# Planned hand-overs of a Macaron block with a selective scan: one margin for each half chunk of scans

**Trace summary.** One profiled execution on the slowest core, in us unless ns is written; L12 is line 12 of the kernel. 1 busy time (PEld: TensorE's weight loads), 2 busy tenths in 40 slices (PEclk: granted clock), 3 DMA queues, 4 the chain that ended last, 5 costly groups with the idle time before them and its releaser, 6 DMA issues. The chain is left out here.

```text
span 2810.7 us, 38179 instructions
## 1 busy us (share of the span) xinstructions
PE 2386.1 (85%) x12266; PEld 1957.2 (70%) x12266; DVE 2461.3 (88%) x3115; ACT 1758.4 (63%) x2995; POOL 2278.1 (81%) x1387
## 2 busy tenths in 40 slices
PE   6779789798678998899988998889988886699968
PEld 5567677577466887677766786677767765478747
DVE  5649998897988999999989998999989988999973
ACT  5466677766657666676657766566657757465531
POOL 2267779979977999699987999789996999888842
PEclk9889899899779999999988999999999987599979
DMA  7655745847566478856687467845778387366624
GB/s 262 232 196 170 250 151 180 300 142 257 186 211 230 137 234 275 310 164 217 220 276 285 145 225 274 317 154 180 242 258 275 128 305 259 101 218 215 218 96 139
DMA packets 293952, 606.66 MB, mean 216 GB/s; under 512 B 23024, under 2 KB 23792, under 8 KB 293744
## 3 DMA queue, kind: packets, MB, share of 16 engines
q1 hardware_dynamic: 293744, 604.13, 63.8%
HBM read 451.47 MB, written 152.57 MB: 215 GB/s over the span
## 5 line engine op out<-in xcount | busy, mean ns | idle before, releaser
L1956 POOL TENSOR_TENSOR sbuf<-dus,bring 128x1024 f32<-128x1024 f32 x512 | 1219.0, 2395 | 162.1 <-PE pt L1428 82.1
L1581 ACT ACTIVATE pa<-dls,cst 128x512 f32<-128x512 f32 x1024 | 699.0, 690 | 515.7 <-DVE sbuf L1756 508.9
L1428 PE MATMUL pt<-ident,sbuf 128*128 128x128 f32 x4096 | 665.7, 300 | 188.6 <-DVE sbuf L1756 60.3
L1428 PEld LDWEIGHTS pt<-ident,sbuf 128*128 128x128 f32 x4096 | 538.1, 154 | 325.9 <-DVE sbuf L1756 92.9
L1347 PE MATMUL pm<-xT,wring 128*128 128x512 f32 x2816 | 711.9, 400 | 18.7 <-DVE xT L1639 6.9
L1756 DVE TENSOR_TENSOR_SCAN sbuf<-pa,carry,sbuf 128x512 f32<-128x512 f32 x512 | 635.1, 1268 | 17.4 <-ACT pa L1581 13.9
L1756 DVE TENSOR_TENSOR_SCAN sbuf<-pa,sbuf 128x512 f32<-128x512 f32 x512 | 606.0, 1207 | 42.0 <-POOL sbuf L1956 24.1
L1359 PE MATMUL pm<-wring,act 128*128 128x512 f32 x2176 | 589.3, 413 | 29.7 <-DVE hd L1684 12.5
L1347 PEld LDWEIGHTS pm<-xT,wring 128*128 128x128 f32 x2816 | 518.1, 190 | 120.7 <-issue 19.4
L1767 DVE SCALAR_TENSOR_TENSOR acc<-pt,cT,acc 128x512 f32<-128x512 f32 x768 | 547.1, 737 | 59.4 <-PE pt L1428 51.9
L1359 PEld LDWEIGHTS pm<-wring,act 128*128 128x128 f32 x2176 | 403.5, 194 | 118.7 <-DVE hd L1684 16.2
(11 more groups left out here) (142 smaller groups left out, 2272.2 us busy)
## 6 DMA issues: line engine op xcount, KB each, us to landing
wring<-wsp SPq DMA_DIRECT2D x408, 512.0 KB, 4.5
bring<-b_d SPq DMA_DIRECT2D x256, 256.0 KB, 3.9
xn_d<-tb SPq DMA_DIRECT2D x24, 1024.0 KB, 9.9
xnb<-xn_d SPq DMA_DIRECT2D x19, 1024.0 KB, 6.9
x_d<-tb SPq DMA_DIRECT2D x16, 1024.0 KB, 5.8
u_d<-hd SPq DMA_DIRECT2D x64, 256.0 KB, 6.8
sg_d<-hd SPq DMA_DIRECT2D x64, 256.0 KB, 4.9
tb<-x_d SPq DMA_DIRECT2D x16, 1024.0 KB, 8.5
```

Source lines behind the costliest of these rows:

```text
L1428: ins = e.matmul(pt[u.pt[tt]][:, k * P:(k + 1) * P], sbuf[:, u.s3, k, tt * P:(tt + 1) * P], ident[:, :], is_transpose=True, start=True, st ...
L1581: e.activation(pa[k % 2][:, :], dls[:, k, :], ACT.Exp, scale=col(C_A + (4 * u.ig + k) * N + u.n)).then_inc(S.a_exp, 1)
L1956: e.tensor_tensor(sbuf[:, u.s3, h * m:(h + 1) * m, :], dus[:, h * m:(h + 1) * m, :], bring[:, u.s2:u.s2 + 1, :].broadcast_to([P, m, TC]), ...
```

**Timings so far.**

- median of 3 runs: 2806.15 us (2800.7 to 2809.84)
- the profiled execution: 2812.57 us
- span of its profile: 2810.7 us
- PE busy: 2386.1 us, 85%
- VectorE (DVE) busy: 2461.3 us, 88%
- ScalarE (ACT) busy: 1758.4 us, 63%
- GpSimd (POOL) busy: 2278.1 us, 81%
- mean granted clock of TensorE: 0.912
- moved by DMA: 606.66 MB, mean 216 GB/s

**Task.**

```python
x = x + 0.5 * ffn(layernorm(x))        # 512 -> 1408 (gate, up), silu(g) * u, -> 512
x = x + attn(layernorm(x))
x = x + 0.5 * ffn(layernorm(x))

# attn: I = 1024 channels, N = 16 states, L = 1024 steps, 4 sequences
h, gate = split(einsum('blh,oh->bol', x, W_in), 2)
h = silu(conv4(h) + conv_b)
ts, Bm, Cm = split(einsum('bil,oi->blo', h, Wx), [128, 144]); each rms-normed
delta = softplus(einsum('blr,ir->bil', ts, Wdt) + dt_bias)
def step(s, inp):
    dA = exp(d_t[..., None] * A)
    s = dA * s + d_t[..., None] * B_t[:, None, :] * u_t[..., None]
    return s, einsum('bin,bn->bi', s, C_t)
y = (scan(step) + D * u) * silu(gate)
out = einsum('bil,hi->blh', y, Wout)
```

**Change tried.** The one `MARGIN` becomes a table of 17 values. Entry 0 holds until the first scan is planned, entry 1 while the first 64 scans are being planned, and so on to entry 16 for the last 64; at the time of a decision the entry is chosen by the number of scans planned so far, and it holds for all engines. The spare time of PE's transposes (`("pe", "t")`) goes from 0.4 to 0.3 us. No instruction, tile or semaphore is changed.

```diff
-SPARE = {("pe", "t"): 0.4, ("act", "t"): 0.0, ("pool", "t"): 0.0, ("act", "s"): 0.0, ("pool", "s"): 0.0}
-MARGIN = 0.12
+SPARE = {("pe", "t"): 0.3, ("act", "t"): 0.0, ("pool", "t"): 0.0, ("act", "s"): 0.0, ("pool", "s"): 0.0}
+
+MARGIN = (0.12, 0.12, 0.03, 0.12, 0.3, 0.15, 0.24, 0.12, 0.06, 0.3, 0.12, 0.18, 0.3, 0.24, 0.09, 0.0, 0.24)
...
-        self.table, self.switched, self.dma = None, 0.0, 0.0
+        self.table, self.switched, self.dma, self.scans = None, 0.0, 0.0, 0
...
-            best = None
+            best, margin = None, MARGIN[min((self.scans + 63) // 64, 16)]
...
-                    spare = 0.0 if eng == "sp" or name == "z" else SPARE.get((eng, name), MARGIN)
+                    spare = 0.0 if eng == "sp" or name == "z" else SPARE.get((eng, name), margin)
...
             out[eng].append(name)
+            self.scans += (eng, name) == ("dve", "s")
```

**Effect.** Change in run time: -0.45%.

| | before | after |
|---|---|---|
| median of 7 runs | 2806.8 us (2799.74 to 2810.52) | 2792.9 us (2791.53 to 2795.58) |
| the profiled execution | 2812.57 us | 2795.58 us |
| span of its profile | 2810.7 us | 2793.8 us |
| VectorE idle in the span | 349.4 us | 335.6 us |
| mean granted clock of TensorE | 0.912 | 0.921 |

The ratio after to before is 0.9955, with a 95% interval of 0.9942 to 0.9968: faster by 0.45%, 13.9 us by the medians. The profile before is of an execution longer than any of its seven timed ones, and the profile after is of the longest of its seven, so the spans of the two profiles lie 16.9 us apart, more than the medians.

What follows compares the result with a forecast made beforehand. VectorE, busy for 88% of the span, was taken as the tightest engine. From 2806 us, 16 us of its waits go and 2 us of PE waiting for scans come back: 2792 us, range 2764 to 2820 us.

Steps and rivals of the forecast that it cites:

- only idle time and TensorE's clock can move, and VectorE's idle time is what to count: Whole kernel: only instruction order changes, so busy time stays; VectorE, the tightest engine, has 349 us idle.
- a sixth of four hand-overs in the middle goes, 16 us of 97.9: 300 to 2300 us: of VectorE's 97.9 us waiting for PE, ACT and POOL, about a sixth, 16 us, goes.
- the end is filling and draining, which the margins touch little: First 300 and last 511 us: VectorE's 187 us idle taken as pipeline filling and draining, touched little by margins.
- 2 us come back as PE waiting for scans, since its transposes are planned closer behind them: PE's transposes, planned with 0.3 in place of 0.4 us, follow scans more closely: 2 us of PE waiting added.
- the clock: 2300 to 2500 us: TensorE granted 0.72; a denser order could lift it, but VectorE is at 90%, so nothing counted.
- The other side: Whole order: rough planner times make it as good as random, giving 2824 us; slower by over 0.3% given 0.21.
- one bad hand-over: At a stage's end: a wait like VectorE's 17.8 us on the down product near the end comes once more.

**Why the prediction was right in sum, and which step of it failed.**

**The cause.** The change compiles another order of the same instructions, and in that order VectorE stands idle 13.8 us less (335.6 against 349.4 us) with 3.1 us less busy time; by these 16.9 us the two profiles differ, and the medians by 13.9 us (2806.8 to 2792.9 us). The idle time went in the second half of the work: between the scans 704 and 832 of 1024 VectorE was idle 19.0 us and not 28.5, and between 832 and 896 it was idle 14.7 us and not 17.8. Which hand-overs of the new order did it is open. No part of the change brings the gain by itself: PE's spare time of 0.3 us alone made the kernel 0.20% slower, the table without it 0.65% slower, the second half of the table without the first 0.67% slower, and the same 16 values dealt to other half chunks 0.45% and 1.72% slower. Only the first half of the table with the 0.3 kept a part of the gain, 0.20%. The table is thus a pick among many orders, and five of the six others tried were slower than the kernel before. The planner, the routine that works out the order with estimated durations before the launch, ends 14.9 us sooner for the change, where the chip gave 13.9. That number could be had from the kernels' code, and the prediction didn't use it.

**Right: only idle time and TensorE's clock can move, and VectorE's idle time is what to count.** The instruction counts are the same; VectorE's busy time moved by 3.1 us. In eight kernels it stays between 2457.2 and 2461.3 us, while its idle time runs from 335.6 to 381.8 us and the time with it. In the Trainium skill, "Trainium Architecture — The Big Picture", section "Inside one NeuronCore", it is stated that each engine has its own instruction stream and meets the others only through semaphores. The traces agree: in the slowest order VectorE's stream stood for 24.0 us until PE's product was there.

**Failed: a sixth of four hand-overs in the middle goes, 16 us of 97.9.** The prediction took a sixth off VectorE's waits for PE's transposes, ACT's exponentials, POOL's products and ACT's tanh. The size of the sum was met (2792 forecast, 2792.9 measured) by a step that did not happen as it was put. Between 300 and 2300 us these four waits went from 97.9 to 102.3 us, and all idle time there from 162.7 to only 159.8. What shrank is spread thinly over many kinds of waits, and it can't be seen in windows fixed in time. At scan 832 of 1024, which both kernels reach at 2284 and 2285 us, VectorE had been idle 246.1 us instead of 257.1, and had 12.2 us more of the other threads' work behind it. The next 64 scans, which run with what is left of that work, took 126.7 us in place of 143.9. The share of a sixth had no source; an eighth or a tenth would have been as well founded, so the close hit is luck.

**Failed: the end is filling and draining, which the margins touch little.** From 2300 us on VectorE's idle time fell from 91.1 to 82.2 us, the largest part of the gain when both are cut at fixed times. The step failed for the stretch up to scan 896, which is reached at 2427.9 us before and 2411.9 us after. From there on it held: both kernels take the same time, 383.1 and 382.1 us, with VectorE idle 74.5 and 74.8 us.

**Failed: 2 us come back as PE waiting for scans, since its transposes are planned closer behind them.** PE's waits for scans grew by 25.6 us (60.3 to 85.9), far over the 2 us, and the kernel was still faster. And the reason was wrong: with PE's 0.3 us alone these waits were 55.2 us, less than before, while the 0.3 us with the first half of the table had 82.7. PE is idle 15% of the span; what it waits for at a scan costs something only where it reaches VectorE, by way of PE itself or of POOL. VectorE's waits for transposes fell slightly over the whole span (51.9 to 48.9 us). POOL's waits for transposes grew (82.1 to 110.8 us), and of that VectorE's waits for POOL's products show little (25.8 to 30.2 us). The term should have been left out. The 0.3 us by itself did cost 6.6 us by the medians, though these waits did not grow with it.

**Left out, and not settled: the clock.** The prediction counted nothing for TensorE's clock. The stretch of low clock from 2300 to 2500 us was granted 0.72 and then 0.74. The mean rose from 0.912 to 0.921, but with PE's spare time alone changed PE was as little busy as after the change (2374.8 against 2372.6 us) and the kernel was slower than before, so less busy time of PE isn't enough for a gain. But the kernel before, always in the same order, took 2792.56 to 2818.39 us in 32 more executions, on the whole less when it was granted more. Those granted 0.920 or more have a median of 2801.0 us, against 2792.9 us for the change at 0.918 to 0.923. About 8 of the 13.9 us are thus seen at a like clock; for the rest it is open whether the clock is a cause or comes with the denser order.

**The other side.** The prediction feared that the planner's times are too rough, and that one bad hand-over comes in. For the change itself this was wrong. As a mechanism it is real: one deal of the values that the planner has 4.6 us shorter than before was 0.45% slower on the chip, and in another deal, the one of 60 that the planner ranks last, a single wait held VectorE for 24.0 us, at a point where the scans had run 16.6 us ahead of the kernel before and their next deltas were not yet there. That second case is a bad hand-over, but not a rough planner: it has 192 us for those 64 scans, and they took 203.3 us. The last wait for the down product, which the prediction feared to see twice, is 17.8 us in both kernels.

**What to carry to other kernels.**

Where a static order is made by a planner with tuned slacks, don't reason from the value of one slack: here no part of the setting carried its effect over to another setting. Judge each setting as a whole by the planner's finishing time, once the planner has been held against the chip on some orders (here 52 to 60 us apart in seven of eight, and 67 in the eighth), and time on the chip whatever differs by less than its scatter. Compare so only settings whose slacks are about equal in the mean, since the planner counts the slacks as time; nothing here shows that it ranks others rightly. Don't keep half of such a setting untimed, and work the table out anew whenever another constant of the planner changes: 0.1 us in one constant turned a gain of 0.45% into a loss of 0.65%. To find where a reordering gains, cut both traces at the same item of work and not at the same microsecond.

**What the runs showed that was not expected.**

- The planner, with durations estimated mostly from each instruction's width and waits added for the hand-overs, meets the chip's time to within 4 us in seven of eight orders, once 55.9 us, the mean difference of these seven, are added. It even has a stall within one half chunk: 192 us planned and 203.3 measured, against 150 and 151.0 in the order before. And it has the short stretch after scan 832: 125 us planned and 126.7 measured for the 64 scans after the change, against 142 and 143.9 before.
- Two executions of the same order stay close in the middle of the kernel: two pairs of kernels with a common order until scan 512 had VectorE idle 199.7 and 197.9 us, and 205.5 and 203.8 us, at that point, and lay 3.4 and 2.4 us apart at scan 384. Whole executions of one order spread far more, 2792.56 to 2818.39 us for the kernel before, so a gain of 14 us needs medians of many executions.
